# A second attention in a new issue order, with its normalisation on ScalarE, and a routing table in one go

### What is the reference?

```python
x = x + L0_xattn(_layernorm(x), ctx, ctx, Wq, Wk, Wv, Wo)       # 16 heads of 8
x = x + L0_ffn(_layernorm(x), ...)    # 8 experts, top 2, and a shared expert
x = x + L1_xattn(_layernorm(x), ctx, Wq, bq, Wk, bk, Wv, bv)    # one head, per sequence
x = x + L1_ffn(_layernorm(x), w1, b1, w2, b2)
...
# L1_ffn: 128 -> 512 -> 128
h = einsum('bsd,df->bsf', x, w1) + b1
h = float2fix(h, 8)                   # round to 1/256
h = pwlin_gelu_basic(h, 8, 8)         # linear between exact GELU values at knots 1/4 apart
h = float2fix(h, 8)
return float2fix(einsum('bsf,fd->bsd', h, w2) + b2, 8)
```

### What was edited?

In the routing stage the table is built in one run of 32 matmuls, the gathers start as soon as the indices are there, and the low parts of two shared-expert chunks (4 and 5) go from GpSimd to VectorE; their down-projections move into the block loop. In the second attention all engines get a new order with the query projection in the same step as the pair; the normalisation goes from VectorE to ScalarE as scale and bias of an activation (with three small operations for the bias), scores and values have one PSUM bank each instead of two, and the powers for norm 3 leave GpSimd's gather loop, the first five as one operation. In the feed-forward the up- and down-projections have one PSUM buffer each instead of two, inputs and normalised rows have tiles of their own, the quantised result shares the buffer of the knots, and ScalarE's tables are loaded ahead.

```diff
# routing, TensorE
             up(3)
-            table(8, 16)
+            table(0, NPICK)
             gate(4)
-            table(16, 24)
+            shared_down(2)
             up(4)
-            table(24, 32)
             gate(5)
-            shared_down(2)
+            shared_down(3)
             up(5)
-            shared_down(3)
             y_back(0)
-            shared_down(4)
             block_experts()
             for s in range(NBLK + 3):
                 if s < NBLK:
                     block_turn(s)
+                if s == 1:
+                    shared_down(4)
                 if s == 2:
                     shared_down(5)
# routing, GpSimd (VectorE gets hid_low(4) and hid_low(NCH_A - 1))
             hid_low(3)
-            hid_low(4)
             hold(pool, "xn_out", 16 * NQ)
             hold(pool, "ids_ready", 1)
             for b in range(NBLK):
                 gather_block(b)
-                if b == 3:
-                    hid_low(NCH_A - 1)
# routing, VectorE
             one_hots(0)
-            products(2)
             one_hots(1)
-            products(3)
             one_hots(2)
             one_hots(3)
-            products(4)
+            products(2)
+            products(3)
             ids_out()
             block_experts()
+            products(4)
             products(5)
+            hid_low(4)
             add_shared(0)
# second attention, TensorE
+            for g in range(NPAIR):
+                q1_turn(g)
+                if g == 0:
+                    y_back(3)
+                if g >= 1:
+                    p1_turn(g - 1)
+                q1_proj(g)
+                if g >= 1:
+                    values1(g - 1)
+                scores1(g)
             ff_turn(0)
-            scores1(NPAIR - 1, 1)
-            p1_turn(NPAIR - 2, 0)
-            keep_warm(4, 1)
-            values1(NPAIR - 2, 0)
             ff_up(0)
-            p1_turn(NPAIR - 1, 1)
+            p1_turn(NPAIR - 1)
             ff_turn(1)
-            values1(NPAIR - 1, 1)
-            pe.wait_ge(S["adiff"], NPAIR)
+            values1(NPAIR - 1)
             ff_up(1)
             ff_turn(2)
# feed-forward, TensorE: one PSUM buffer
             def ff_up(k):
...
-                if k >= 2:
-                    pe.wait_ge(S["n_ready"], k - 1)
+                if k >= 1:
+                    pe.wait_ge(S["n_ready"], k)
# second attention, ScalarE
+            def q1_normal(g):
+                act.wait_ge(S["rstd2"], g + 1)
+                if g >= 2:
+                    act.wait_ge(S["axT_done"], g - 1)
+                for t in (2 * g, 2 * g + 1):
+                    act.activation(shift[:, one(t)], mv[:, one(t), 0], ACT.Identity,
+                                   scale=rstd[:, one(t)]).then_inc(S["shift2"], 1)
+                act.wait_ge(S["shift2"], 3 * g + 2)
+                act.activation(shift[:, 2 * g:2 * g + 2], shift[:, 2 * g:2 * g + 2], ACT.Identity,
+                               scale=-1.0).then_inc(S["shift2"], 1)
+                act.wait_ge(S["shift2"], 3 * g + 3)
+                for i in range(2):
+                    t = 2 * g + i
+                    n = act.activation(xn[:, g % 2, i, :], x[:, t, :], ACT.Identity, scale=rstd[:, one(t)],
+                                       bias=shift[:, one(t)])
+                n.then_inc(S["axn_ready"], 1)
...
+            load_table(ACT.Exp)
+            q1_normal(0)
+            keep_y(NQ - 1)
+            for g in range(NPAIR):
+                if g >= 1:
+                    exps1(g - 1)
+                q1_high(g)
+                if g >= 1:
+                    keep_p1T(g - 1)
+                q1_keep(g)
+                if g + 1 < NPAIR:
+                    q1_normal(g + 1)
             ff_high(0)
-            keep_p1T(NPAIR - 2, 0)
-            exps1(NPAIR - 1, 1)
+            exps1(NPAIR - 1)
+            load_table(ACT.Gelu)
             ff_n(0)
# second attention, VectorE
+            combine(0)
+            combined_stats(0)
+            add_shared(2)
+            for g in range(NPAIR):
+                if g >= 1:
+                    diffs1(g - 1)
+                if g + 1 < NPAIR:
+                    combine(g + 1)
+                q1_low(g)
+                if g + 1 < NPAIR:
+                    combined_stats(g + 1)
+                if g == 0:
+                    add_shared(3)
+                if g >= 1:
+                    sums1(g - 1)
+                    add_v(g - 1)
+            ff_low(0)
+            diffs1(NPAIR - 1)
+            ff_knots(0)
+            ff_low(1)
+            sums1(NPAIR - 1)
+            add_v(NPAIR - 1)
+            ff_knots(1)
+            ff_low(2)
# second attention, GpSimd
-            for g in range(NPAIR + 1):
-                if g < NPAIR:
-                    gather_rows(g)
-                if g >= 1:
-                    rstds(g - 1, 2)
-                if g >= 5:
-                    rstds(g - 5, 3)
...
+            gather_rows(0)
+            gather_rows(1)
+            rstds(0, 2)
+            gather_rows(2)
+            for g in range(1, NPAIR):
+                rstds(g, 2)
+                if g + 2 < NPAIR:
+                    gather_rows(g + 2)
+            done = 0
+            for n in (NPAIR - 3, 1, 1, 1):
+                rstds(done, 3, n)
+                for g in range(done, done + n):
+                    centre_and_scale(g, xn_all[:, 2 * g:2 * g + 2, :], 3, "fxn_ready")
+                done += n
```

More of the change, by code:

```diff
@@ L80 @@
 C_COLS = C_BK + 1
+WARM_FF = 4
 WARM_UP = 7
-WARM_FF = 4
 R_W8, R_POS, R_IOTA, R_ID = 0, 8, 136, 264
@@ L292, in two_layers @@
         quarter = sb("quarter", [P, 1])
+        fT_hi_, fT_lo_ = carve(arena_r, [2 * PW, 2 * PW])
+        fT_hi = fT_hi_.rearrange("p (s n) -> p s n", s=2)
+        fT_lo = fT_lo_.rearrange("p (s n) -> p s n", s=2)
+        shift = sb("shift", [P, NT])
+        spare = sb("spare", [1, 2])
         ident = const[:, C_ID:C_ID + P]
@@ L702, in _, with keep_warm, q1_turn, q1_proj @@
                     up(n)
-            def q1_turn(g, s):
+            def keep_warm(n, bank):
+                for _ in range(n):
+                    pe.matmul(ps[:, bank, 0:PW], w_hi[:, 0:P], w_hi[:, 0:PW], start=True, stop=True)
+            def q1_turn(g):
                 pe.wait_ge(S["axn_ready"], g + 1)
-                if after(g, 1):
+                if g >= 1:
                     pe.wait_ge(S["axT_lo"], g)
                 for i in range(2):
-                    mm = pe.transpose(ps[:, 0, i * P:(i + 1) * P], xn[:, s, i, :], ident)
+                    mm = pe.transpose(ps[:, 0, i * P:(i + 1) * P], xn[:, g % 2, i, :], ident)
                 mm.then_inc(S["axT_done"], 1)
-            def q1_proj(g, s):
+            def q1_proj(g):
                 pe.wait_ge(S["axT_hi"], g + 1)
                 pe.wait_ge(S["axT_lo"], g + 1)
-                if after(g, 1):
+                if g >= 1:
                     pe.wait_ge(S["aq_kept"], g)
-                split3(pe, ps[:, 7, 0:PW], W_Q1, xT_hi[:, s], xT_lo[:, s]).then_inc(S["aq_done"], 1)
-            def scores1(g, s):
+                else:
+                    pe.wait_ge(S["sh_added"], 2)
+                split3(pe, ps[:, 7, 0:PW], W_Q1, xT_hi[:, g % 2], xT_lo[:, g % 2]).then_inc(S["aq_done"], 1)
+            def scores1(g):
                 pe.wait_ge(S["aq_kept"], g + 1)
-                if after(g, 2):
-                    pe.wait_ge(S["adiff"], g - 1)
+                if g >= 1:
+                    pe.wait_ge(S["adiff"], g)
                 for i in range(2):
@@ L726, in scores1 @@
                         tok = slice(i * P + b * SEQ, i * P + (b + 1) * SEQ)
-                        mm = pe.matmul(ps[b * SEQ:(b + 1) * SEQ, 2 + s, i * SEQ:(i + 1) * SEQ],
-                                       q1T[:, s, tok], k1T[:, g * PW + tok.start:g * PW + tok.stop], start=True, stop=True)
+                        mm = pe.matmul(ps[b * SEQ:(b + 1) * SEQ, 6, i * SEQ:(i + 1) * SEQ],
+                                       q1T[:, g % 2, tok], k1T[:, g * PW + tok.start:g * PW + tok.stop],
+                                       start=True, stop=True)
@@ L729, in scores1, with p1_turn @@
                 mm.then_inc(S["as_done"], 1)
-            def p1_turn(g, s):
+            def p1_turn(g):
                 pe.wait_ge(S["aexp_done"], g + 1)
-                if after(g, 1):
+                if g >= 1:
                     pe.wait_ge(S["apT_kept"], g)
+                else:
+                    pe.wait_ge(S["sh_added"], NQ)
                 for i in range(2):
-                    mm = pe.transpose(ps[:, 4, i * P:(i + 1) * P], pblk[:, s, i], ident)
+                    mm = pe.transpose(ps[:, 1, i * P:(i + 1) * P], pblk[:, g % 2, i], ident)
@@ L737, in p1_turn, with values1 @@
                 mm.then_inc(S["apT_done"], 1)
-            def values1(g, s):
+            def values1(g):
                 pe.wait_ge(S["apT_kept"], g + 1)
-                if after(g, 2):
-                    pe.wait_ge(S["x3_ready"], 2 * (g - 1))
```

(187 more changed lines are left out.)

101 lines of the change are left out of this document (32 added, 69 removed).

### Where does the old version spend its time?

How to read it: one execution, slowest core, us unless ns; L and a number is a source line. 1 busy time by engine, 2 the same in 40 slices (tenths; PEclk the granted TensorE clock), 3 DMA queues, 4 the chain that set the end, 5 groups by cost and what they waited for, 6 DMA issues and landing times.

```text
span 352.3 us, 8257 instructions
## 1 busy us (share of the span) xinstructions
PE 264.8 (75%) x2762; PEld 223.2 (63%) x2762; DVE 259.0 (74%) x684; ACT 174.1 (49%) x383; POOL 179.5 (51%) x234
## 2 busy tenths in 40 slices
PE   5688578887787969959999999723754576587954
PEld 4587455665566948839999987422533355487854
DVE  5899769999998387524666755665766766999992
ACT  3668466666662051225666644403322236568761
POOL 2545727898875017187776705476755345430000
PEclk9989969999999566978999999955555559999998
DMA  7115300103101100012443451111110000000001
GB/s 250 52 32 197 159 2 4 60 3 87 31 0 33 32 1 0 0 32 67 107 106 96 98 72 40 37 30 40 45 30 22 16 2 0 2 1 31 17 31 45
DMA packets 14145, 16.78 MB, mean 48 GB/s; under 512 B 2288, under 2 KB 11504, under 8 KB 13984
## 3 DMA queue, kind: packets, MB, share of 16 engines
q1 hardware_dynamic: 11840, 11.72, 10.7%
q0 software_dynamic: 2272, 4.66, 6.1%
HBM read 11.72 MB, written 4.65 MB: 46 GB/s over the span
## 4 chain that ended last, share of the span: by engine, by line
DVE 39%; PE 22%; issue 19%; POOL 12%; DMA 4%; ACT 2%; DVEq 0%; SPq 0%; POOLq 0%; ACTq 0%
POOL arena_f L1766 5%; DVE arena_f L1232 5%; DVE xn L1164 4%; POOL arena_f L1774 4%; DVE rowmax L1222 4%; DVE arena_f L1608 3%; DMA arena_f<-xn_rows,ids 3%; DVE arena_f L1627 2%; PE ps L455 2%; DVE moments L1148 2%; POOL rstd L1676 2%; PE ps L578 2%; DVE arena_f L1598 2%; PE ps L442 2%; DVE xT_lo L1169 2%
## 5 line engine op out<-in xcount | busy, mean ns | idle before, releaser
L1766 POOL DMA_INDIRECT arena_f<-xn_rows,ids x39 | 37.1, 950 | 13.4 <-issue 13.4
L1774 POOL DMA_INDIRECT arena_f<-y_rows,slot_u x32 | 31.7, 992 | 20.1 <-DMA y_rows<-arena_f 11.4
L1676 POOL TENSOR_TENSOR rstd<-veps,minus_half 128x2 f32<-128x2 f32 x32 | 22.9, 715 | 29.9 <-DVE veps L1157 26.9
L1169 DVE TENSOR_TENSOR xT_lo<-ps,xT_hi 128x128 fp32r<-128x128 f32 (+1 forms) x63 | 21.5, 342 | 15.4 <-ACT xT_hi L974 7.1
L336 PE MATMUL ps<-xT_hi,w_hi 128*128 128x256 f32 x48 | 15.9, 332 | 13.1 <-issue 7.5
L1164 DVE TENSOR_SCALAR xn<-x,mv,rstd 128x128 f32<-128x128 f32 x32 | 16.1, 571 | 11.2 <-POOL rstd L1676 10.9
L629 PE MATMUL ps<-down_x,arena_f 128*128 x156 | 23.9, 275 | 0.1
L1427 DVE TENSOR_TENSOR arena_f<-arena_f,ps 128x176 f32<-128x176 f32 x39 | 13.2, 338 | 13.5 <-ACT arena_f L980 10.1
L909 ACT ACTIVATE arena_f<-arena_f 128x1024 f32<-128x1024 f32 x16 | 16.9, 1057 | 12.1 <-DVE arena_f L1232 12.1
L904 ACT COPY arena_f<-ps 128x512 f32<-128x512 f32 x32 | 17.4, 589 | 10.4 <-PE ps L455 10.4
L1222 DVE TENSOR_REDUCE rowmax<-ps 128x8 f32<-128x512 f32 x32 | 20.5, 682 | 1.4 <-PE ps L442 1.4
(11 more groups left out here) (204 smaller groups left out, 925.1 us busy)
## 6 DMA issues: line engine op xcount, KB each, us to landing
y_rows<-arena_f SPq DMA_DIRECT2D x39, 64.0 KB
arena_f<-in_moe SPq DMA_DIRECT2D x4, 496.0 KB, 3.9
down_x<-in_down SPq DMA_DIRECT2D x1, 1408.0 KB, 7.9
arena_f<-in_ctx SPq DMA_DIRECT2D x8, 128.0 KB, 2.3
xn_rows<-xn_all SPq DMA_DIRECT2D x4, 256.0 KB, 3.3
out<-x SPq DMA_DIRECT2D x8, 128.0 KB, 1.9
x<-in_x SPq DMA_DIRECT2D x1, 768.0 KB, 6.2
arena_f<-xn_rows,ids POOLq DMA_INDIRECT x39
```

The lines of the kernel that those rows point to most:

```text
L1169: return dve.tensor_tensor(out, src, high.bitcast(F32), ALU.subtract).then_inc(S[done], 1)
L1676: pool.tensor_tensor(rstd[:, cols], veps[:, cols], minus_half[:], ALU.pow).then_inc(S[f"rstd{norm}"], 1)
L1766: pool.indirect_dma_start(xg[:, b % 4], None, xn_d, bass.IndirectOffsetOnAxis(ap=ids[:, b:b + 1], axis=0)).then_inc(S[f"xg_in{b % 4}"], 16)
L1774: pool.indirect_dma_start(y_g[:, j], None, y_d, bass.IndirectOffsetOnAxis(ap=slot_u[:, j:j + 1], axis=0)).then_inc(S[f"yg_in{g % 2}"], 16)
```

### How long did it take before?

| | before |
|---|---|
| median time, us | 353.22 |
| profiled execution: own time / span, us | 354.3 / 352.3 |
| TensorE busy (share of the span) | 264.8 us (75%) |
| VectorE busy | 259.0 us (74%) |
| ScalarE busy | 174.1 us (49%) |
| GpSimd busy | 179.5 us (51%) |
| granted TensorE clock, mean | 0.855 |
| chain that ended last, by engine | DVE 39%, PE 22%, issue 19%, POOL 12%, DMA 4% |

### What did the forecast say?

It took GpSimd's in-order queue to set the pace in routing and second attention; 353.2 - 1.8 (routing) - 4 (attention) + 2 (feed-forward entry) = 349.4 us. It predicted 349.5 us, range 344.0 to 354.5.

### Faster or slower?

New time over old: 0.966, so faster.

| | before | after |
|---|---|---|
| median time, us | 353.23 | 341.27 (340.20 to 342.22, 4 runs) |
| ratio | 1 | 0.966 (95% interval 0.963 to 0.969) |
| profiled execution: own time / span, us | 354.3 / 352.3 | 340.92 / 339.0 |

The kernel became 12.0 us faster. Two of the eight executions of the kernel before that were timed beside the experiments, and one of the five of the last experiment's kernel, took 8 us or more longer at a mean granted clock of 0.833; the ratios leave them out. The first lines of the page of after: span, then busy time, share and instruction count by engine.

The account below looks back on a forecast made before the run.

Parts of the forecast that it names:

- Routing: Routing stage: two low parts moved to VectorE let the fifth gather start sooner; 1.8 us gain, bounds 0 and 2.9.
- The attention: Second attention: norm 3 out of GpSimd's gather loop, where it held up gathers; 3 to 5 us gain over eight pairs.
- the old loop ran three pairs ahead and its first pairs came faster: Second attention: first pairs came faster than 9.3 us, so the gain was put at 3 to 5 us, not 15.
- VectorE's list: Second attention: VectorE needs about 6.4 to 7 us per pair, from 21.3 of 31 us busy over some 3.3 pairs.
- the entry to the feed-forward: Feed-forward start: one PSUM buffer makes the second up-projection wait for the first's eviction, TensorE at 0.50 clock; 2 us more.
- The steady loop: Feed-forward after its entry: the steady loop should keep its period; nothing added to or taken from the sum.

Follow-up runs that it names:

- the last experiment's kernel: The kernel after with the whole routing stage put back as before; measured 343.03 us, ratio 0.971 (0.966 to 0.976).

### Why was the prediction wrong?

**The outcome and its cause.** The kernel went from 353.2 to 341.3 us; 349.5 us, in a range from 344.0 to 354.5, had been forecast. The largest part comes from a ring between GpSimd and VectorE that the old order of the second attention had closed: a norm-3 power in front of four gathers, a norm-2 power behind them, a normalisation on VectorE that waits for it, and behind that the residual add that the next norm-3 power needs. It ran at 9.29 us per turn with both engines idle for almost 3 us in each. Taking the powers out of the loop of the old kernel, and nothing else, brought the period to 6.43 us, the attention from 64.70 to 58.96 us, and the time to 0.983 (0.976 to 0.990) of the old one. The new order opens the ring by itself too: with the norm-3 powers put back into the gather loop of the new kernel the pairs stayed at 6.03 us and the attention at 55.89 us, against 55.74, since each of these powers then finds its input ready.

**Routing: right in size.** The forecast counted 1.8 us, from low parts that leave GpSimd's gather list, as a choice between 0 and 2.9. The first combine came 1.79 us earlier, and the new kernel with the old routing stage took 343.03 us, 1.8 more than 341.27, in intervals that overlap; that the size was hit this closely is in part luck. The table in one go was no part of it: the operation that writes the indices started at 146.82 us, before at 146.77.

**The attention: right mechanism, gain too small by half.** The forecast saw that norm 3 held up the gathers, and then wrote down 3 to 5 us; the stretch from the first norm-2 power on GpSimd to the first knots of the feed-forward (VectorE rounds the first up-projected values to knots) lost 8.96 us. Two steps were off. The first is that "the old loop ran three pairs ahead and its first pairs came faster" was used to discount the gain without pricing it. The ring turned only twice, so its removal is worth 2 x 2.86 = 5.7 us, more than the whole of the forecast. The second is VectorE's list, put at 6.4 to 7 us per pair from 21.3 us of work over 3.3 pairs. The 3.3 are 31 us divided by the ring's period, but that stretch holds four residual adds (256.46, 265.74, 275.02 and 281.45 us), so VectorE had 5.3 us of work per pair; in the new loop it has 4.4. That the period came out at 6.04 us, not far from 6.4, is luck: it is no full list but the new ring, from the residual add through the next pair's scores, softmax and values to the next add.

The rest of the 8.96 us, about 3.2 us, is the new order and the move of the normalisation to ScalarE. With the normalisation put back on VectorE in the new kernel, the pairs took 6.62 us instead of 6.04 and the stretch 58.44 us instead of 55.74, so in the traces that move is worth 2.7 us; the median times differ by 1.7 us. By difference about half a microsecond is left to the order once the powers are out of the loop, and not in the period, where 6.62 us stands against 6.43 in the old order.

**The step that failed outright: the entry to the feed-forward.** The forecast added 2 us, since with one PSUM buffer the second up-projection has to wait for the eviction of the first and TensorE would run it at the lower clock. Neither happened as said. The wait was no new one: in both kernels the second up-projection also needs the low part of its input, which VectorE takes behind the first knots, and those need the same eviction. First knots, low part and first matmul of the second up-projection, in the timelines of before and of after:

```profile
294.52 0.69 DVE L1598 TENSOR_SCALAR arena_f<-arena_f 128x1024 int32<-128x1024 int32 x1
295.86 0.42 DVE L1169 TENSOR_TENSOR xT_lo<-ps,xT_hi 128x256 fp32r<-128x256 f32 x1
296.42 0.36 PE L802 MATMUL ps<-ones_r,bias_r 128*128 128x256 f32 x1 [0.96 <-DVE xT_lo L1169]
```

```profile
283.78 0.69 DVE L1555 TENSOR_SCALAR arena_f<-arena_f 128x1024 int32<-128x1024 int32 x1 [4.46 <-ACT arena_f L1054]
285.11 0.42 DVE L1157 TENSOR_TENSOR arena_r<-ps,arena_r 128x256 fp32r<-128x256 f32 x1
285.63 0.36 PE L780 MATMUL ps<-ones_r,bias_r 128*128 128x256 f32 x1 [0.58 <-issue]
```

It starts 1.90 us behind the first knots with two buffers and 1.85 us with one, and from the first knots to the first difference (VectorE subtracts an item's two GELU values) it took 7.12 us before and 7.04 after. The lower clock met the first up-projection instead, which lies ahead of the first knots: its matmuls were issued 0.21 us apart, in the old kernel mostly 0.12. For the second the granted clock stood at 1.00 in the trace of the new kernel (the columns are length, busy time and count of PE, PEld, DVE, ACT and POOL, granted clock, DMA share and GB/s):

```profile
278.00:283.80 5.80, 4.56 (x20) 4.23 (x20) 1.15 (x6) 3.18 (x6) 4.82 (x8) 0.54 0.00 0
283.80:288.90 5.10, 3.06 (x22) 2.67 (x22) 3.74 (x13) 3.69 (x6) 0.67 (x1) 1.00 0.00 0
```

That was chance. In the kernel with the normalisation back on VectorE, whose feed-forward has the same order, the clock rose as the first up-projection ended too, but had fallen again when the second ran:

```profile
284.00:287.00 3.00, 1.40 (x11) 0.97 (x9) 1.62 (x3) 2.50 (x4) 0.61 (x1) 1.00 0.00 0
287.50:290.50 3.00, 3.00 (x16) 3.00 (x15) 1.63 (x8) 0.67 (x1) 0.69 (x1) 0.50 0.00 0
```

There first knots to first difference took 8.27 us, and 8.05 us with the norm-3 powers put back, where the clock fell in the middle of the second up-projection. So about 1 us of the forecast's 2 can occur, by the clock and not by the buffer.

The Trainium skill, page "TensorE: Matmul & The Clock Gate", section "Part 1: The HAM clock gate (the "warmup" mystery)", says that the clock has two levels, that it goes by how busy the engine has lately been, and that the moment of the step varies between executions. The granted clocks of 1.00 and 0.50 for the same up-projection in two near-identical kernels agree with that.

**The steady loop: right that it would not suffer, but it gained.** From the third to the last difference it took 27.45 us, before 28.08, with one PSUM buffer for each projection instead of two. The Trainium skill, page "Perfetto Trace Analysis", section "Optimizing Tensor Performance", advises independent matmul groups to rotate through PSUM banks so that an eviction overlaps the next group. Here no loss shows from the rotation that went, where the chain of waits runs mostly through VectorE, busy 21.44 of the 22 us from 300 to 322.

What the forecast put at nothing is a gain of 1.8 us from the first to the last difference. In the old kernel, whose normalised rows share two tiles, GpSimd still normalises three pairs behind the first knots of the second item, and VectorE's operations beside it take longer (first two rows); in the new kernel, where these rows have tiles of their own, GpSimd is done at 291.04 us and the same operation takes 1.23 us (third row):

```profile
307.66 1.45 DVE L1617 SCALAR_TENSOR_TENSOR arena_f<-arena_f 128x1024 f32<-128x1024 int32 x1
308.20 1.38 POOL L1691 TENSOR_TENSOR xn<-xn,rstd 128x256 f32<-128x256 f32 x1 [0.17 <-POOL xn L1688]
296.29 1.23 DVE L1569 SCALAR_TENSOR_TENSOR arena_f<-arena_f 128x1024 f32<-128x1024 int32 x1
```

VectorE's operations of the old kernel that are longer than the same ones later in its loop add up to 1.25 us between the first and the third difference and 0.63 us behind it; the two stretches lost 1.20 and 0.63 us. No run moves these normalisations alone, so the cause is read from the traces and not shown by an experiment.

### What carries over to other kernels?

When a loop has a period and no engine is full in it, look for a row that returns in the chain of waits and write down what lies between two returns: if the way leaves an engine and comes back through another's list, it is a ring, and its length is the period whatever the busy shares say. Before a shared buffer is priced as a new wait, look for what already waits for the same event in the old kernel. Then count how often the ring turns, and price its removal by the period of what limits the loop next (here 9.29 to 6.43 us, twice), not by a general discount. A small operation in an in-order list costs its wait and everything queued behind it: a 0.7 us power cost 2.86 us per turn, and the same power in the same place did not lengthen the pairs once its input was ready.

### What did the runs show that I had not expected?

- Within the new loop GpSimd's own work (a power and four gathers, from 251.22 to 257.20 us 5.98 us apart, with 0.2 us of waiting for VectorE) is nearly as long as the ring of 6.04 us, yet another 0.67 us on it in each of two pairs did not lengthen them: in the new kernel the gathers of a pair begin 8 us ahead of the combine that needs them (252.13 and 260.35 us for pair 6).
- The normalisation is faster on VectorE (0.60 us) than on ScalarE with its bias made by three small operations (about 1.6 us from the first to the last), and in the traces the move still gained 2.7 us in the attention, because ScalarE's part lies outside the ring.
- Executions of the new kernel spread over 2 us (340.20 to 342.22); the fastest of them had the highest mean granted clock, 0.863, and the others 0.844 to 0.852. The entry to the feed-forward, at 7.04 to 8.27 us in three traces with the same order there, can make about 1 us of such a spread; whether it does was not tested. Those of the old kernel spread over 1 us in one set of runs and over 3.4 us in the other.
